# Scaling a graph network's weights behind the degree count, and keeping rows less their mean while targets are counted

## The chip, the cores and the metric

One NeuronCore of one Trainium2 chip runs the whole program. The metric is the device time of one execution in microseconds (us). Of the kernel before three runs gave 2714.63, 2714.74 and 2718.73 us; the median is 2714.74 us.

## The reference, cut to what matters

Four layers follow each other on a graph of 6250 nodes (256 features) and some 106,000 edges. The change lies in the preparation of the first, a three-step graph convolution on the layer-normalised rows:

```python
x = x + _L0_gnn_ref(_layernorm(x, axis=-1), edge_index, L0_gnn_W1, ...)
x = x + _L0_ffn_ref(_layernorm(x, axis=-1)[None], ...)[0]
x = x + _L1_gnn_ref(_layernorm(x, axis=-1), edge_index, ...)
x = x + _L1_ffn_ref(_layernorm(x, axis=-1)[None], ...)[0]

def _gcn_layer(h_in, W, b, src, dst, norm, deg_inv, n):
    h = h_in @ W
    msg = h[src] * norm[:, None]
    agg = jax.ops.segment_sum(msg, dst, num_segments=n)
    return agg + h * deg_inv[:, None] + b

deg = jax.ops.segment_sum(jnp.ones(src.shape[0], x.dtype), dst, num_segments=n) + 1.0
dinv_sqrt = jax.lax.rsqrt(deg)
```

## The kernel before

The kernel is hand-written for the five engines: each stage is a block in which every engine has its own list of instructions, and semaphores tie the lists together. At a stage's end all engines meet at a barrier. Nodes are cut into 49 tiles of 128 rows. Two stages are touched.

**Loading and counting** (`load_and_count`). SP loads the edges' targets (`dst`, L239, L240), then all rows of `x` in one transfer and a tail (L243, L245), then sources and zeros for a later stage. ACT's queue loads the weights w1, w2, w3 and biases (L353 to L358). DVE first waits for all six of these (`w_landed`), squares w1 (L150), and takes part in making a power of two per column, `power`, from the column sums that PE makes (L305, sums in PSUM bank 0). It scales b1 and w1 by it (L162, L164); PE turns `power` (L310), and DVE scales w2 by its inverse (L167, L170). Only then does DVE wait for the targets and split them into high and low digits (L173 to L177). The degrees are counted by matmuls of one-hot matrices: DVE makes a pair of one-hot buffers for 16 chunks of edges (`put`, L187), PE multiplies them (L315, L322, L327), in 52 groups over two buffers. Behind the counting come small steps between PE and DVE: totals (L333, L204), places (L334, L338, L206), group sizes (L336), row places (L340, L342), first places (L345), which DVE turns into list and row indices (L208 to L220), and the scale of every row (L224 to L234). Meanwhile ACT, once all of `x` has landed, goes through the 49 tiles with three steps at lags 0, 1 and 2: the sum of each row (L364), minus the mean (L370), and the sum of squares of the row less its mean (L375). `tile_loop` writes this as 14 tiles in line and a loop behind them. The root of the degrees, turned by PE (L349), goes to DRAM (L257) before the stage ends.

**Preparing** (`prepare`). POOL loads 10 edge lists and 22 row lists with indirect transfers (L501, L510). Per tile DVE makes normalised, scaled rows in a ring (L528), ACT keeps their high half as f16 (L585), DVE the rest (L533), and SP stores the tile to the table (L618). DVE splits list 0 behind tile 2 and the nine others behind tile 20 (L541 to L551), in buffers that lie in the memory of `agg`; PE turns the digits (L606), ACT keeps them (L589). Behind the last tile DVE waits for the row lists and works them out (L563 to L579). The next stage (`sum_edges`, tag e1) starts behind the barrier and gathers rows from the table.

## Time and profile before

| | |
|---|---|
| median of three runs | 2714.74 us |
| the profiled execution's own time | 2719.97 us |
| its span (first to last instruction) | 2718.3 us |
| busy over the span: PE, DVE, POOL, ACT | 84%, 58%, 53%, 38% |
| loading and counting, up to the barrier | about 0 to 130 us |
| preparing, up to the barrier | about 131 to 184 us |

The profile is of one execution. Its times count from the start of the span. A line such as L187 is the line of the kernel before. An idle time in brackets is that of the engine just ahead of the instruction, with what ended it.

### The profile page before, as it was taken

The page shows a single profiled execution, that of the slowest core. Times are in us where ns is not written, and L with a number is a line of the kernel's source. Part 1 is how long each engine was busy: PE and PEld are TensorE (multiplying, and loading weights), DVE is VectorE, ACT ScalarE, POOL GpSimd, SP SyncE. Part 2 cuts the span into 40 slices and gives each one's busy share as a digit, 9 for nine tenths or more (in the row PEclk, how much of TensorE's full clock was granted, in tenths as well). Part 3 has the DMA queues.
Part 4 walks back from the last instruction along what each step waited for, and adds up shares of the span by engine and source line. Part 5 has one row for each costly group of instructions (what it writes and reads, how often), then busy time and mean ns, then how long its engine had stood idle before and what let it go on. Part 6 is the DMA issues. An engine that isn't in the chain of part 4 may idle for free. (4 is left out here: it accounts for less than half of the span.)

```text
span 2718.3 us, 41490 instructions
## 1 busy us (share of the span) xinstructions
PE 2277.3 (84%) x14122; PEld 1641.4 (60%) x14122; DVE 1575.0 (58%) x2963; ACT 1045.5 (38%) x2553; POOL 1437.3 (53%) x1573
## 2 busy tenths in 40 slices
PE   6726999999985999999889996799986540899996
PEld 5714666666662555555545554699964530799996
DVE  7797999999984111111111108566686871577776
ACT  5144555555540011010100003455566540666663
POOL 1066777777704767777376644011102737266666
PEclk9997999999997999999999998899988555899998
DMA  7046888888835666666389973100013321332210
GB/s 241 9 147 230 304 314 310 308 297 303 283 123 204 215 200 207 214 200 206 116 281 301 297 252 98 36 0 0 0 35 90 108 60 55 96 97 67 87 34 3
DMA packets 241309, 436.87 MB, mean 161 GB/s; under 512 B 40982, under 2 KB 202024, under 8 KB 235895
## 3 DMA queue, kind: packets, MB, share of 16 engines
q1 hardware_dynamic: 179448, 241.32, 27.6%
q0 software_dynamic: 54688, 128.21, 15.1%
q10 hardware_dynamic: 7008, 65.21, 6.2%
q8 instruction: 95, 1.56, 0.2%
q14 instruction: 70, 0.57, 0.1%
HBM read 330.07 MB, written 116.37 MB: 164 GB/s over the span
## 5 line engine op out<-in xcount | busy, mean ns | idle before, releaser
L869 POOL DMA_INDIRECT e_row_ring<-table,row_source x620 | 594.1, 958 | 266.9 <-issue 225.8
L1424 POOL DMA_INDIRECT e_row_ring<-table,row_source x360 | 344.9, 958 | 230.3 <-issue 190.4
L973 PE MATMUL ps<-e_counts,x 128*128 128x512 f16 (+1 forms) x1372 | 400.9, 374 | 12.1 <-DMA e_counts<-counts 11.5
L1546 PE MATMUL ps<-e_counts,x 128*128 128x512 f16 (+1 forms) x1568 | 390.8, 374 | 18.6 <-DMA e_counts<-counts 16.8
L813 ACT CAST e_staging<-ps 128x392 f16<-128x392 f32 x640 | 307.9, 487 | 249.1 <-PE ps L964 227.1
L907 DVE TENSOR_TENSOR e_hot_hi<-digits,ps 128x1568 f16<-128x1568 f16 x160 | 284.8, 1780 | 0.0
L964 PEld LDWEIGHTS ps<-e_hot_hi,e_hot_lo 128*128 128x128 f16 x1280 | 178.6, 146 | 139.2 <-ACT e_staging L813 27.0
L973 PE MATMUL ps<-e_counts,agg 128*128 128x512 f16 x980 | 234.8, 381 | 16.2 <-DMA e_counts<-counts 16.2
L964 PE MATMUL ps<-e_hot_hi,e_hot_lo 128*128 128x196 f16 x1280 | 219.4, 258 | 19.8 <-DVE e_hot_hi L907 14.2
L1546 PEld LDWEIGHTS ps<-e_counts,x 128*128 128x128 f16 x1568 | 152.9, 98 | 134.3 <-DMA e_counts<-counts 17.2
L904 DVE TENSOR_TENSOR e_hot_lo<-digits,ps 128x1024 f16<-128x1024 f16 x160 | 194.8, 1217 | 53.1 <-PE ps L964 52.0
L1008 PE MATMUL ps<-e_row_ring,e_row_hot 128*128 128x256 f16 (+1 forms) x1240 | 211.0, 262 | 7.5 <-DMA e_row_ring<-table,row_source 7.5
L894 DVE TENSOR_TENSOR e_row_hot<-row_place,ps 128x1280 f16<-128x1280 f16 x62 | 91.8, 1483 | 211.0 <-PE ps L1008 210.7
L1456 DVE TENSOR_TENSOR e_row_hot<-row_place,ps 128x1280 f16<-128x1280 f16 x36 | 53.5, 1487 | 266.4 <-PE ps L1574 256.6
L1982 POOL TENSOR_TENSOR x<-x,beta 128x256 f32 (+1 forms) x49 | 38.7, 817 | 266.8 <-DVE agg L2031 266.8
L1008 PEld LDWEIGHTS ps<-e_row_ring,e_row_hot 128*128 128x128 f16 x1240 | 119.6, 99 | 77.4 <-DMA e_row_ring<-table,row_source 10.2
L973 PEld LDWEIGHTS ps<-e_counts,x 128*128 128x128 f16 x1372 | 130.3, 98 | 22.2 <-DMA e_counts<-counts 12.0
L1902 PE MATMUL ps<-exp_w_hi,exp_hid_lo 128*128 128x256 f32 x512 | 143.4, 280 | 0.0
L1902 PE MATMUL ps<-exp_w_hi,exp_hid_hi 128*128 128x256 f32 x512 | 142.7, 279 | 0.0
L1902 PE MATMUL ps<-exp_w_lo,exp_hid_hi 128*128 128x256 f32 x512 | 142.6, 278 | 0.0
L973 PEld LDWEIGHTS ps<-e_counts,agg 128*128 128x128 f16 x980 | 88.3, 98 | 89.8 <-DMA e_counts<-counts 17.4
L1574 PE MATMUL ps<-e_row_ring,e_row_hot 128*128 128x256 f16 x720 | 137.4, 273 | 1.2 <-DMA e_row_ring<-table,row_source 1.2
(423 smaller groups left out, 5036.7 us busy)
## 6 DMA issues: line engine op xcount, KB each, us to landing
e_counts<-counts SPq DMA_DIRECT2D x161, 896.0 KB
counts<-e_staging ACTq DMA_DIRECT2D x40, 1568.0 KB
exp_w<-in_ffn_w SPq DMA_DIRECT2D x16, 1024.0 KB
e_row_ring<-table,row_source POOLq DMA_INDIRECT x980
table<-x SPq DMA_DIRECT2D x98, 128.0 KB, 1.9
e_counts<-counts SPq DMA_DIRECT2D x14, 672.0 KB
x<-slots SPq DMA_DIRECT2D x64, 130.0 KB, 5.2
heads_table<-proj_out SPq DMA_DIRECT2D x49, 130.0 KB, 3.0
```

The costliest lines, as they stand in the source:

```text
L813: nc.scalar.copy(staging[:, t % STAGING, :, at * cell:(at + 1) * cell] .rearrange("p h (g d) -> p h g d", g=2), pair_ps(n).rearrange("p (g ...
L869: nc.gpsimd.indirect_dma_start(out=row_ring[:, x % (row_groups * G), :], out_offset=None, in_=table[:, :], in_offset=bass.IndirectOffsetOn ...
L894: nc.vector.tensor_tensor(row_hot[:, n % 2, :, :], m.row_place[:, listed(n // 2), first:first + half_tile].unsqueeze(2) .to_broadcast([P, ...
L904: nc.vector.tensor_tensor(hot_lo[:, i % HOT_SETS, :, :], m.digits[:, 0, at].unsqueeze(1).to_broadcast([P, P, HOT_SET]), scale_ps(P).unsque ...
L907: nc.vector.tensor_tensor(hot_hi[:, i % HOT_SETS, :, :], m.digits[:, 1, at].unsqueeze(2).to_broadcast([P, HOT_SET, W]), scale_ps(W).unsque ...
L964: mm = nc.tensor.matmul(pair_ps(n)[:, side * W:(side + 1) * W], hot_lo[:, i % HOT_SETS, :, j], hot_hi[:, i % HOT_SETS, j, :], start=True, ...
L973: mm = nc.tensor.matmul(block_ps(b, k), own[:, h, half_of(k, half)], ring[:, n % S, 0:tiles_of(b), h % L, :], start=(h == 0 and half == 0) ...
L1008: mm = nc.tensor.matmul(row_ps(i), row_hot[:, x // half_tile % 2, c % half_tile, :], row_ring[:, x % (row_groups * G), half * width:(half ...
L1424: nc.gpsimd.indirect_dma_start(out=row_ring[:, x % (row_groups * G), :], out_offset=None, in_=table[:, :], in_offset=bass.IndirectOffsetOn ...
L1546: mm = nc.tensor.matmul(block_ps(b, k), m.h[:, h, half_of(k, half)], ring[:, n % S, 0:tiles_of(b), h % L, :], start=(h == 0 and half == 0) ...
L1574: mm = nc.tensor.matmul(row_ps(), row_hot[:, x // half_tile % 2, c % half_tile, :], row_ring[:, x % (row_groups * G), half * D:(half + 1) ...
L1902: last = nc.tensor.matmul(out, left[i], right[j], start=start and n == 0, stop=stop and n == 2, skip_group_check=True)
```

## The change

In `load_and_count` the weights' block moves on DVE from ahead of the targets to behind the last one-hot buffer: the squares (now L180, L181) ahead of the degrees' eviction, the rest between the small steps that follow. On PE the column sums (now L327, in bank 7) follow the last counting matmul, and the turning of `power` (now L342, in bank 2) follows the places. `x` is loaded in seven groups of seven tiles, each with its own semaphore. ACT works group by group: seven row sums, one instruction for minus the mean of seven tiles, then the rows less their mean are written to `agg` (now L379), and their squares are summed from there (now L383). In `prepare` the ring is gone: ACT makes the high half of a tile from `agg` times the row's scale (now L577), DVE the low half in one instruction (now L529). The lists' buffers move to a tensor of their own, `scratch`. The diff, with hunks cut where lines only move:

```diff
@@ -122,8 +123,9 @@
-        scrap, minus_mean = buf("scrap", [P, TILE_RING, D]), buf("minus_mean", [P, TILE_RING])
-        summed, centred, squared = ctx.sem("summed"), ctx.sem("centred"), ctx.sem("squared")
+        scrap, minus_mean = buf("scrap", [P, 2, TILE_RING, D]), buf("minus_mean", [P, m.tiles])
+        summed, centred, shifted, squared = ctx.sem("summed"), ctx.sem("centred"), ctx.sem("shifted"), ctx.sem("squared")
+        rows_landed = [ctx.sem(f"x_landed{i}") for i in range(ceil_div(m.tiles, TILE_RING))]
...
@@ -145,29 +147,6 @@
-
-            dve.wait_ge(m.w_landed, 16 * 6)
-            nc.vector.tensor_tensor(square[:], m.w1[:], m.w1[:], ALU.mult).then_inc(w_squared, 1)
-            link(nc.vector.tensor_tensor(b_square[:], m.b1[:], m.b1[:], ALU.mult))
-            dve.wait_ge(w_summed, 1)
-            link(nc.vector.scalar_tensor_tensor(bound[:], m.ps[:, 0, 0:D], float(D), b_square[:], ALU.mult, ALU.max))
...
-            nc.vector.tensor_scalar(power[:].bitcast(I32), power_i[:], 23, None,
-                                    ALU.logical_shift_left).then_inc(w_squared, 1)
-            dve.wait_ge(w_squared, 2)
-            nc.vector.tensor_tensor(m.b1[:], m.b1[:], power[:], ALU.mult)
-            for k in range(DK):
-                nc.vector.scalar_tensor_tensor(m.w1[:, k, :], m.w1[:, k, :], 1.0 / ROW_SCALE, power[:],
-                                               ALU.mult, ALU.mult)
-            dve.wait_ge(w_spread, 1)
-            link(nc.vector.tensor_scalar(inverse[:].bitcast(I32), m.ps[:, 1:1 + DK, 0:1].rearrange("p k o -> p (k o)")
-                                         .bitcast(I32), -1.0, float(254 << 23), ALU.mult, ALU.add))
-            for k in range(DK):
-                link(nc.vector.tensor_scalar(m.w2[:, k, :], m.w2[:, k, :], inverse[:, k:k + 1], None, ALU.mult))
 
             dve.wait_ge(targets_landed, 32)
@@ -197,13 +176,37 @@
                 for h in range(2):
                     dve.wait_ge(group_used, g * 2 + (1 + h))
                     put(g * 2 + (2 + h), h)
+            dve.wait_ge(m.w_landed, 16 * 6)
+            nc.vector.tensor_tensor(square[:], m.w1[:], m.w1[:], ALU.mult).then_inc(w_squared, 1)
+            nc.vector.tensor_tensor(b_square[:], m.b1[:], m.b1[:], ALU.mult).then_inc(b_squared, 1)
             dve.wait_ge(group_used, groups)
             nc.vector.tensor_copy(count[:, 0:m.tiles], deg_ps).then_inc(deg_done, 1)
             nc.vector.tensor_scalar(deg[:], deg_ps, 1.0, None, ALU.add).then_inc(deg_done, 1)
             dve.wait_ge(tiles_summed, 1)
             nc.vector.tensor_copy(tile_total[0:m.tiles, :], total_ps.to_broadcast([m.tiles, P])).then_inc(totals_kept, 1)
+            dve.wait_ge(w_summed, 1)
+            dve.wait_ge(b_squared, 1)
+            link(nc.vector.scalar_tensor_tensor(bound[:], m.ps[:, 7, 0:D], float(D), b_square[:], ALU.mult, ALU.max))
...
+            nc.vector.tensor_scalar(power[:].bitcast(I32), power_i[:], 23, None,
+                                    ALU.logical_shift_left).then_inc(w_squared, 1)
             dve.wait_ge(placed, 1)
             nc.vector.tensor_copy(places[:, 0:m.tiles], places_ps).then_inc(places_kept, 1)
+            dve.wait_ge(w_squared, 2)
+            nc.vector.tensor_tensor(m.b1[:], m.b1[:], power[:], ALU.mult)
+            for k in range(DK):
+                nc.vector.scalar_tensor_tensor(m.w1[:, k, :], m.w1[:, k, :], 1.0 / ROW_SCALE, power[:],
+                                               ALU.mult, ALU.mult)
+            dve.wait_ge(w_spread, 1)
+            link(nc.vector.tensor_scalar(inverse[:].bitcast(I32),
+                                         m.ps[:, 2, 0:DK * P].rearrange("p (k n) -> p k n", k=DK)[:, :, 0]
+                                         .bitcast(I32), -1.0, float(254 << 23), ALU.mult, ALU.add))
+            for k in range(DK):
+                nc.vector.tensor_scalar(m.w2[:, k, :], m.w2[:, k, :], inverse[:, k:k + 1], None, ALU.mult)
             dve.wait_ge(grouped, 1)
             nc.vector.tensor_copy(first_i[:], first_ps).then_inc(first_made, 1)
...
@@ -220,7 +223,6 @@
             nc.vector.tensor_tensor(m.row_index[:], row_i[:], row_step[:], ALU.add)
 
             dve.wait_ge(squared, m.tiles)
-            nc.vector.tensor_scalar(m.mean[:], sums[:], 1.0 / D, None, ALU.mult)
             nc.vector.tensor_scalar(veps[:], squares[:], 1.0 / D, EPS, ALU.mult, ALU.add).then_inc(veps_done, 1)
...
@@ -240,9 +242,11 @@
             sp.wait_ge(pads_zero, 3)
-            sp.dma_start(m.x[:, 0:m.full_tiles, :],
-                         a["x"][0:n_main, :].rearrange("(t p) d -> p t d", p=P)).then_inc(m.x_landed, 16)
-            sp.dma_start(m.x[0:m.tail_nodes, m.full_tiles, :], a["x"][n_main:m.nodes, :]).then_inc(m.x_landed, 16)
+            for g in range(len(rows_landed)):
+                lo, hi = g * TILE_RING, min((g + 1) * TILE_RING, m.full_tiles)
+                sp.dma_start(m.x[:, lo:hi, :],
+                             a["x"][lo * P:hi * P, :].rearrange("(t p) d -> p t d", p=P)).then_inc(rows_landed[g], 16)
+            sp.dma_start(m.x[0:m.tail_nodes, m.full_tiles, :], a["x"][n_main:m.nodes, :]).then_inc(rows_landed[-1], 16)
             sp.dma_start(m.src[:, 0:m.full_chunks], a["src_main"]).then_inc(sources_landed, 16)
...
@@ -299,17 +303,6 @@
 
         @block.tensor
         def _(pe):
-            pe.wait_ge(w_squared, 1)
-            pe.wait_ge(ones_made, 1)
-            for k in range(DK):
-                last = nc.tensor.matmul(m.ps[:, 0, 0:D], m.ones[:], square[:, k, :], start=(k == 0), stop=(k == DK - 1))
-            last.then_inc(w_summed, 1)
-            pe.wait_ge(w_squared, 2)
-            pe.wait_ge(ident_made, 1)
-            for k in range(DK):
-                last = nc.tensor.transpose(m.ps[:, 1 + k, 0:P], power[:, k * P:(k + 1) * P], m.ident[:])
-            last.then_inc(w_spread, 1)
@@ -328,6 +321,11 @@
                                       stop=(j == GROUP - 1), skip_group_check=True)
             mm.then_inc(group_used, 1)
 
+            pe.wait_ge(w_squared, 1)
+            pe.wait_ge(ones_made, 1)
+            for k in range(DK):
+                last = nc.tensor.matmul(m.ps[:, 7, 0:D], m.ones[:], square[:, k, :], start=(k == 0), stop=(k == DK - 1))
+            last.then_inc(w_summed, 1)
             pe.wait_ge(deg_done, 1)
             pe.wait_ge(matrices_made, 1 + 2 * Q)
             nc.tensor.matmul(total_ps, count[:, 0:m.tiles], m.ones[:, 0:1], start=True, stop=True).then_inc(tiles_summed, 1)
@@ -337,6 +335,12 @@
             pe.wait_ge(totals_kept, 1)
             nc.tensor.matmul(places_ps, tile_total[0:m.tiles, :], m.before[0:m.tiles, 0:m.tiles], start=False, stop=True,
                              skip_group_check=True).then_inc(placed, 1)
+            pe.wait_ge(w_squared, 2)
+            pe.wait_ge(deg_done, 2)
+            pe.wait_ge(ident_made, 1)
+            for k in range(DK):
+                last = nc.tensor.transpose(m.ps[:, 2, k * P:(k + 1) * P], power[:, k * P:(k + 1) * P], m.ident[:])
+            last.then_inc(w_spread, 1)
...
@@ -357,26 +361,27 @@
-            def sum_rows(t, j, again, round_):
-                if again:
-                    act.wait_ge(squared, t + (1 - TILE_RING))
-                    nc.scalar.nop(nofuse=True)
-                nc.scalar.activation(scrap[:, j, :], tile_of(m.x, t), ACT.Identity,
-                                     accum_out=sums[:, ds(t, 1)]).then_inc(summed, 1)
-
...
-                nc.scalar.mul(minus_mean[:, j:j + 1], sums[:, ds(t, 1)], -1.0 / D).then_inc(centred, 1)
...
-                nc.scalar.activation(scrap[:, j, :], tile_of(m.x, t), ACT.Square, bias=minus_mean[:, j:j + 1],
-                                     accum_out=squares[:, ds(t, 1)]).then_inc(squared, 1)
-
-            act.wait_ge(m.x_landed, 32)
-            tile_loop(act, m.tiles, [(0, sum_rows), (1, centre), (2, square_rows)])
+            R = TILE_RING
+            for g in range(len(rows_landed)):
+                group = range(g * R, min((g + 1) * R, m.tiles))
+                last_group = g == len(rows_landed) - 1
+                act.wait_ge(rows_landed[g], 32 if last_group else 16)
+                for t in group:
+                    if g:
+                        act.wait_ge(squared, t + 1 - R)
+                    nc.scalar.activation(scrap[:, 0, t % R, :], m.x[:, t, :], ACT.Identity,
+                                         accum_out=sums[:, t:t + 1]).then_inc(summed, 1)
+                act.wait_ge(summed, group[-1] + 1)
+                nc.scalar.mul(minus_mean[:, group[0]:group[-1] + 1], sums[:, group[0]:group[-1] + 1],
+                              -1.0 / D).then_inc(centred, 1)
+                act.wait_ge(centred, g + 1)
+                for t in group:
+                    nc.scalar.activation(m.agg_flat[:, t * D:(t + 1) * D], m.x[:, t, :], ACT.Identity,
+                                         bias=minus_mean[:, t:t + 1]).then_inc(shifted, 1)
+                for t in group:
+                    act.wait_ge(shifted, t + 1)
+                    nc.scalar.activation(scrap[:, 1, t % R, :], m.agg_flat[:, t * D:(t + 1) * D], ACT.Square,
+                                         accum_out=squares[:, t:t + 1]).then_inc(squared, 1)
             act.wait_ge(deg_done, 2)
             nc.scalar.activation(root[:], deg[:], ACT.Sqrt).then_inc(root_done, 1)
...
@@ -467,7 +472,7 @@
-        ring = buf("ring", [P, R, D])
+        scratch = buf("scratch", [P, 7 * G * P + GATHERED[0] * 2 * CHUNKS])
...
-        part = lambda i, n: m.agg_flat[:, i * G * P:(i + n) * G * P]
+        part = lambda i, n: scratch[:, i * G * P:(i + n) * G * P]
...
-        row_lists = m.agg_flat[:, 7 * G * P:7 * G * P + n_gathered * 2 * CHUNKS].bitcast(I32)\
+        row_lists = scratch[:, 7 * G * P:7 * G * P + n_gathered * 2 * CHUNKS].bitcast(I32)\
...
@@ -520,18 +524,10 @@
-            def rows(t):
-                j = t % R
-                if t >= R:
-                    dve.wait_ge(high_kept, t + 1 - R)
-                    dve.wait_ge(low_kept, t + 1 - R)
-                nc.vector.tensor_scalar(ring[:, j, :], m.x[:, t, :], m.mean[:, t:t + 1], m.scale[:, t:t + 1],
-                                        ALU.subtract, ALU.mult).then_inc(rows_ready, 1)
-
             def low_rows(t):
                 dve.wait_ge(high_kept, t + 1)
-                nc.vector.tensor_tensor(m.h[:, t, D:2 * D], ring[:, t % R, :], m.h[:, t, 0:D],
-                                        ALU.subtract).then_inc(low_kept, 1)
+                nc.vector.scalar_tensor_tensor(m.h[:, t, D:2 * D], m.agg_flat[:, t * D:(t + 1) * D], m.scale[:, t:t + 1],
+                                               m.h[:, t, 0:D], ALU.mult, ALU.subtract).then_inc(low_kept, 1)
...
@@ -552,12 +548,9 @@
 
             split_after = {2: 0, 20: 1}
             for t in range(m.tiles):
-                rows(t)
-                if t:
-                    low_rows(t - 1)
+                low_rows(t)
                 if t in split_after:
                     split_lists(split_after[t])
-            low_rows(m.tiles - 1)
             dve.wait_ge(rows_landed, 16 * n_gathered)
             dve.wait_ge(row_ids_made, 1)
             nc.vector.tensor_copy(m.row_source[:], row_lists[:, :, 0, :])
@@ -581,8 +574,8 @@
         @block.scalar
         def _(act):
             def keep_high(t):
-                act.wait_ge(rows_ready, t + 1)
-                nc.scalar.copy(m.h[:, t, 0:D], ring[:, t % R, :]).then_inc(high_kept, 1)
+                nc.scalar.activation(m.h[:, t, 0:D], m.agg_flat[:, t * D:(t + 1) * D], ACT.Identity,
+                                     scale=m.scale[:, t:t + 1]).then_inc(high_kept, 1)
 
             def keep_digits(g):
                 act.wait_ge(turned, g + 1)
```

Three places of the program's order, as printed. DVE, from its first instructions to the end of the loading stage's counting setup; before:

```order
L140 MEMSET zero 128x260
L150 TENSOR_TENSOR square<-w 128x512
L151 TENSOR_TENSOR b_square<-b 128x256
L153 SCALAR_TENSOR_TENSOR bound<-ps,b_square 128x256
L154 TENSOR_SCALAR bound<-bound 128x256
L155 TENSOR_SCALAR power_i<-bound 128x256
```

and now:

```order
L142 MEMSET zero 128x260
L152 TENSOR_SCALAR hi_i<-dst 128x832
L153 TENSOR_SCALAR lo_i<-dst 128x832
L155 CAST hi<-hi_i 128x832
L156 CAST lo<-lo_i 128x832
```

The digits of the targets are now DVE's first work behind its memsets. PE, behind the last group of counting; before:

```order
L327 MATMUL ps<-hot_hi,hot_lo 128x49 x16
L333 MATMUL ps<-ones,count 49x1
L334 MATMUL ps<-count,before 128x49
L336 MATMUL ps<-count,pick_all 128x10 x4
L338 MATMUL ps<-before,tile_total 128x49
L340 MATMUL ps<-count,ones 128x49
L342 MATMUL ps<-places,ones 128x22
L345 MATMUL ps<-places,pick_first 128x10 x4
```

and now:

```order
L320 MATMUL ps<-hot_hi,hot_lo 128x49 x16
L327 MATMUL ps<-square,ones 128x256 x2
L331 MATMUL ps<-ones,count 49x1
L332 MATMUL ps<-count,before 128x49
L334 MATMUL ps<-count,pick_all 128x10 x4
L336 MATMUL ps<-before,tile_total 128x49
L342 MATMUL ps<-ident,power 128x128 x2
L344 MATMUL ps<-count,ones 128x49
L346 MATMUL ps<-places,ones 128x22
L349 MATMUL ps<-places,pick_first 128x10 x4
```

Two column sums and two transposes have entered PE's chain of small steps. DVE in preparing; before, the first tiles around list 0 (the pair L528, L533 goes on to tile 48):

```order
L528 TENSOR_SCALAR prep_ring<-x,mean,scale 128x256 x2
L533 TENSOR_TENSOR x<-prep_ring,x 128x256
L528 TENSOR_SCALAR prep_ring<-x,mean,scale 128x256
L533 TENSOR_TENSOR x<-prep_ring,x 128x256
L541 TENSOR_SCALAR agg<-prep_lists 128x128
```

and now, from list 0's last step to the row lists:

```order
L547 TENSOR_REDUCE prep_misses<-prep_scratch 128x1
L529 SCALAR_TENSOR_TENSOR x<-agg,scale,x 128x256 x18
L537 TENSOR_SCALAR prep_scratch<-prep_lists 128x1152
L538 TENSOR_SCALAR prep_scratch<-prep_lists 128x1152
L539 TENSOR_SCALAR prep_scratch<-prep_lists 128x1152
L540 TENSOR_SCALAR prep_scratch<-prep_lists 128x1152
L541 TENSOR_TENSOR prep_scratch<-prep_scratch,group_id 128x1152
L543 SCALAR_TENSOR_TENSOR prep_scratch<-prep_scratch 128x1152
L545 TENSOR_TENSOR prep_scratch<-prep_scratch 128x1152
L547 TENSOR_REDUCE prep_misses<-prep_scratch 128x9
L529 SCALAR_TENSOR_TENSOR x<-agg,scale,x 128x256 x28
L556 COPY row_source<-prep_scratch 128x440
```

One instruction per tile is left on DVE, and the order of lists among tiles is as before.

## Rows read from the trace of the kernel before

**Rows 1.** Busy time by stretch: us, busy (count) of PE, PEld, DVE, ACT, POOL; PEclk; DMA; GB/s

```profile
19.30:119.80 100.50, 87.26 (x832) 79.89 (x832) 89.58 (x112) 49.76 (x246) 0.00 (x0) 1.00 0.35 108
...
130.60:178.00 47.40, 5.99 (x20) 3.30 (x20) 44.66 (x115) 22.27 (x59) 32.35 (x34) 1.00 0.57 167
```

**Rows 2.** DMA from 0 to 5 us: packets, MB, share by queue; KB, us to landing by issue

```profile
q1 hardware_dynamic: 164, 0.43, 24.7%
...
w<-in_gnn_w ACTq DMA_DIRECT2D x2, 256.0 KB, 4.6
```

**Rows 3.** Timeline, first 20 us: start, us, engine, line, tiles [idle before <-releaser]

```profile
12.01 0.69 DVE L150 TENSOR_TENSOR square<-w 128x512 f32<-128x512 f32 x1 [10.31 <-DMA b<-in_gnn_b]
...
12.76 2.07 PE L305 MATMUL ps<-square,ones 128*128 128x256 f32 x4 [12.76 <-DVE square L150]
...
17.39 0.69 PE L310 MATMUL ps<-ident,power 128*128 128x128 f32 x2 [2.56 <-DVE power L159]
...
19.35 0.59 DVE L173 TENSOR_SCALAR hi_i<-dst 128x832 int32<-128x832 int32 x1
```

**Rows 4.** Timeline behind the counting, 119 to 129 us, DVE and PE

```profile
119.83 0.21 DVE L201 COPY count<-ps 128x49 f32<-128x49 f32 x1 [1.84 <-PE ps L327]
...
120.09 0.33 PE L333 MATMUL ps<-ones,count 128*49 128x1 f32 x2 [0.30 <-DVE count L201]
...
126.24 0.17 DVE L208 CAST first_i<-ps 128x10 int32<-128x10 f32 x1 [2.74 <-PE ps L345]
```

**Rows 5.** PE groups (mean ns) at 1 to 124, 370 to 540, 826 to 860 us; its stretch

```profile
L340 PE MATMUL ps<-count,ones 128*128 128x49 f32 x2 | 0.7, 430 | 0.0
...
L1019 PE MATMUL ps<-ident,e_row_sum 128*128 128x128 f32 x14 | 2.7, 272 | 0.0
...
825.00:862.00 37.00, 8.25 (x22) 4.20 (x23) 16.18 (x51) 2.46 (x5) 15.35 (x16) 0.50 0.65 233
...
L1114 PE MATMUL ps<-n_w_abs,n_peaks 128*128 128x256 f32 x4 | 2.1, 674 | 0.8 <-DVE n_peaks L1172 0.8
```

**Rows 6.** ACT groups by line (busy us, mean ns), 0 to 200 us; and L1194 of the whole run

```profile
L375 ACT ACTIVATE scrap<-x,minus_mean 128x256 f32 (+1 forms) x49 | 24.3, 496 | 0.0
...
L364 ACT ACTIVATE scrap<-x 128x256 f32 (+1 forms) x49 | 19.8, 404 | 23.3 <-DMA x<-in_x 23.3
...
L370 ACT ACTIVATE minus_mean<-row_sums 128x1 f32 (+1 forms) x49 | 9.2, 187 | 0.0
...
L1194 ACT ACTIVATE x<-n_biased,dinv 128x256 f16<-128x256 f32 x49 | 24.9, 508 | 40.9 <-DVE n_biased L1136 40.9
```

**Rows 7.** Timeline of preparing, 130 to 179 us: POOL's list loads, DVE

```profile
131.40 1.15 POOL L501 DMA_INDIRECT prep_lists<-in_lists,list_index  x1 [123.68 <-POOLq L76]
...
134.81 0.31 DVE L541 TENSOR_SCALAR agg<-prep_lists 128x128 int32<-128x128 int32 x1 [2.22 <-DMA prep_lists<-in_lists,list_index]
...
148.52 1.34 DVE L541 TENSOR_SCALAR agg<-prep_lists 128x1152 int32<-128x1152 int32 x1
...
172.06 1.01 POOL L510 DMA_INDIRECT agg<-in_row_lists,row_index  x1 [0.30 <-issue]
...
177.98 0.38 DVE L563 COPY row_source<-agg 128x440 int32<-128x440 int32 x1
```

**Rows 8.** Timeline, 154 to 156 us, POOL and DVE; groups by line to 200 us

```profile
154.78 1.08 POOL L510 DMA_INDIRECT agg<-in_row_lists,row_index  x1 [0.30 <-issue]
155.06 1.36 DVE L547 SCALAR_TENSOR_TENSOR agg<-agg 128x1152 f32<-128x1152 f32 x1
...
L869 POOL DMA_INDIRECT e_row_ring<-table,row_source x12 | 11.5, 959 | 15.5 <-issue 15.2 <-PE ps L1008 0.3
...
L533 DVE TENSOR_TENSOR x<-prep_ring,x 128x256 f16<-128x256 f32 x49 | 20.3, 414 | 0.3 <-ACT x L585 0.2
```

**Rows 9.** PE group of counts times rows, at 233 to 257 us and at 262 to 286 us

```profile
L973 PE MATMUL ps<-e_counts,x 128*128 128x512 f16 x8 | 4.2, 630 | 11.5 <-DMA e_counts<-counts 11.5
...
L973 PE MATMUL ps<-e_counts,x 128*128 128x512 f16 x65 | 19.4, 378 | 0.0
```

More of the change, by code:

```diff
@@ L486, in prepare @@
         misses, seen, strays, stray = buf("misses", [P, G]), buf("seen", [P, G]), buf("strays", [P, G]), buf("stray", [P, 1])
-        rows_ready, high_kept, low_kept, turned, kept = (sem("rows"), sem("high_kept"), sem("low_kept"), sem("turned"),
-                                                         sem("kept"))
+        high_kept, low_kept, turned, kept = sem("high_kept"), sem("low_kept"), sem("turned"), sem("kept")
         lists_landed = [sem(f"lists_landed{i}") for i in range(len(parts))]
@@ L2903, in graph_network @@
         m.slots_zeroed = ctx.enter_context(nc.semaphore("slots_zeroed"))
-        m.x_landed, m.w_landed = (ctx.enter_context(nc.semaphore(name)) for name in ("x_landed", "w_landed"))
+        m.w_landed = ctx.enter_context(nc.semaphore("w_landed"))
         m.zero_made = ctx.enter_context(nc.semaphore("zero_made"))
```

17 lines of the change are left out of this document (6 added, 11 removed).

## The prediction

> **What bounds the kernel now.** I read the busy time by stretch first, then the timeline of the first 185 us, then groups by line for durations. The stretch of counting, 19.3 to 119.8 us, shows DVE at 89.58 and PE at 87.26 of 100.5 us, while ACT has 49.76 us of work there and POOL none [rows 1]: DVE and PE hand one-hot buffers to each other, and everything behind waits for the last one. That stretch could begin when the targets are there. Instead DVE stands still for 10.31 us until the last weight transfer lands at 12.01, then scales weights, and reaches the targets at 19.35 [rows 3]. The DMA view says where they were: by 5.0 us the SP queue (q1) has moved 0.43 MB, which is the 415 KB of targets, since they are first in it [rows 2].
>
> In preparing, DVE is busy for 44.66 of 47.4 us and ACT for 22.27 [rows 1]. POOL sends its 32 list loads next to that; the first goes at 131.40, the last at 172.06, and DVE asks for the last at 177.98, without idle time [rows 7]. So DVE bounds this stage, with POOL some 3 us behind it. From there on (stages up to 2718 us) the change touches nothing, and what is won or lost before 184 us should be carried to the end as it is.
>
> **The change, part by part**, against the profiled execution's 2719.97 us. It is 5.2 us above the median of the runs, 2714.74.
>
> *Start of counting.* L173 starts at 19.35 [rows 3]. It will start when both target transfers are complete. 0.43 MB is through at 5.0 [rows 2], which is the lower end; the upper end is 6.4, the 4.6 us from issue to landing of a weight transfer that went out beside it [rows 2] on top of an issue shortly before 2. I take 5.5, next to the lower end, since the bytes are seen through. That is 19.35 - 5.5 = **-13.85 us** (-14.3 to -12.9). All seven matrix and scaling steps of DVE leave this path, and the wait for weights as well. The 52 groups keep their pace: DVE and PE do what they did, and the transfers of x already ran beside the first of them.
>
> *Squares.* 0.69 us [rows 3] for L150 and about 0.4 for L151 now follow the last one-hot buffer. DVE waits 1.84 us there for PE [rows 4], so they cost nothing; without that cover they would cost 1.1.
>
> *Behind the counting.* Here PE is the path: L327 ends just ahead of 119.8, L333 starts at 120.09, and the last of the small steps releases DVE at 126.24 after 2.74 us of idle time [rows 4]. PE gets two things more. The four column-sum passes took 2.07 us [rows 3]; they stand ahead of L331 (L333 before) and replace its 0.30 us of idle time [rows 4], so +1.8. The two turnings of `power` took 0.69 [rows 3], so +0.7. Does `power` come in time? Its seven links on DVE took at most the 2.56 us that PE idled between sums and turning [rows 3]; behind the sums PE now has totals, places and sizes to do for about the 3 us from 120.09 to 123.29 - 0.1, so PE waits for it hardly. DVE's scaling of b1, w1 and w2, some 2.1 us, lies beside the turning, the row places and the first places on PE (over 3.5 us), so nothing. The mean (L223) goes: -0.1. Sum **+2.4**. Queued behind these steps on DVE are the list indices and so POOL's first list load: the whole stage end moves by the term. 
>
> *ACT while targets are counted.* Before: 49.76 us of work in this stretch [rows 1], begun 23.3 us late, when all of x had landed [rows 6]. Now per tile: a sum with read-out, 404 + 187 ns; the shift, with a pointer operand for the bias like L375, 496; the square without one, like L364, 404 + 187 [rows 6]. That is 1.68 us, less 0.09 of overlap for each of five instructions (as before, where five that add up to 1.46 us took 1.0 a tile), so 1.21, and 59 us for 49 tiles. Seven times 0.19 for minus the mean and at most 0.4 for waits on its own results make it 63. The first group lands at about 9.5, so ACT ends at about 73, and counting at 119.8 - 13.85 = 106. It costs nothing; it would if a tile took over 1.97 us. Loading x in seven pieces moves the same bytes behind the same targets: nothing.
>
> *Preparing.* DVE's 49 tiles lose L528, and ACT no longer waits for DVE. ACT now has a pointer operand in L577 (508 ns, as L1194 [rows 6], 0.41 with overlap), DVE one of L533's kind with two inputs (414 ns [rows 8], up to 0.48 with its pointer). List 0 still arrives 3.4 us after its load began [rows 7]. The nine others are issued by about 144.2 and landed at 146.4, so their split starts there rather than at 148.52 [rows 7]; eight steps of up to 1.34 us [rows 7] end it at about 157. ACT needs the digits for its tiles from 24 on: nine pairs of 0.68 and sixteen of 0.41 bring it to 169.5, DVE with it. Then the row lists are late next: the last load goes at 172.06, takes 1.01, and the first one landed 2.26 us behind its end (131.40 + 1.15 to 134.81) [rows 7], so 175.3 against DVE's 177.98: **-2.7**. Of the 16 us that L528 had, POOL lets through only these. Ends: 0 (POOL or the stores hold it longer) to -4.3 (POOL goes at 959 + 300 ns, as L869 beside other work [rows 8], rather than at 1.31 a load, 31 times: -1.6).
>
> Sum: -13.85 + 2.4 - 2.7 = **-14.15 us**. That gives 2705.8 for the profiled execution, and 2714.74 - 14.15 = **2700.6** for the median.
>
> **The rivals.**
>
> 1. *Only the start pays.* DVE and ACT come to 177.98 or the row lists land later under denser stores. For it: stores go out at twice their rate. Against it: 5.8 us of slack. 2700.6 + 2.7 = 2703.3. 0.10.
>
> 2. *DVE's two-input steps hold POOL.* A list load took 1.08 us beside L547, and 0.96 elsewhere [rows 8]. DVE's two-input instructions come denser now, beside some 18 of the 32 loads. If each such load waited for a whole instruction of 0.45 us, the last would land at 183.4: +5.4 where I have -2.7, so 2708.7. Against it: 1.36 us of L547 cost POOL only 0.12 [rows 8]. 0.05. The Trainium skill, SBUF — State Buffer, SBUF: two separate sides, states such a lock between DVE and GpSimd for the whole instruction; by it this rival would hold.
>
> 3. *The counting doesn't start with the targets*, because something else that I can't see is late (say 12 us, when weights land): 12 - 5.5 = 6.5 less, 2707.1. 0.05.
>
> 4. *ACT becomes the last.* Waiting for its own results at each shifted tile, over 1.97 us a tile; at 2.25 a tile it ends 14 us later, and the time is 2714. Against it: five instructions a tile took 1.0 us with two such waits. 0.03, no change.
>
> 5. *Slower: PE loses its clock in e1.* L973 took 630 ns near 240 us and 378 near 275 [rows 9]; each us at the slow pace loses 0.4. If the earlier start left PE at the lower clock for 49 us more of e1, where it is the bound, that would be 19.6 lost: 2720.2; it decides from 35 us on. For it: such stretches exist, and PE waits 11.5 us for counts in one of them [rows 9]. Against it: e1 has its order and work unchanged. 0.03.
>
> **How the numbers follow.** The forecast has 0.74. Ends of its terms and a scatter of the runs of some 2 us give 2697 to 2705; to hold 8 in 10 with rivals 1 and 3 I take 2696.5 to 2707.5. A measurement can tell 0.2%, or 5.4 us, from no change: above 2709.3 it is no longer faster. Forecast and rivals 1 to 3 are faster, 0.94, less 0.01 for chance; rival 4 and that, 0.04; rival 5, 0.03, rounded to 0.93, 0.04 and 0.03.
>
> **What would show it.** L152 at 5.0 to 6.4 us; the last counting matmul near 106; `first_i` 8.9 us behind it instead of 6.4; ACT's last square near 73; POOL's last list load near 160.7 (172.06 - 11.4), with DVE idle before L556 until about 164; the rest of the program 14 us early. I am wrong if DVE is busy up to L556, if ACT's squares go on past 106, if POOL's loads spread beyond 1.4 us each, or if e1 shows a longer stretch at half clock.

## The result, and the profile after

The changed kernel takes **2703.36 us** in the median (5 runs, 2702.97 to 2704.24) against 2715.57 before (5 runs next to them, 2714.63 to 2718.73): ratio **0.9951**, 95% interval 0.9939 to 0.9963, so 13.3 us less (10.0 to 16.6). The forecast was 2700.6 and -14.15 us, with 2696.5 to 2707.5 as its range. The profiled execution of the changed kernel took 2702.97 us, with a span of 2701.3.

Timeline of the changed kernel from 5 to 12 us, POOL, DVE and PE:

```profile
5.47 0.29 POOL L290 TENSOR_SCALAR_AFFINE_SELECT pick_first<-pick_first 128x128 f32<-128x128 f32 x1
5.49 0.71 DVE L152 TENSOR_SCALAR hi_i<-dst 128x832 int32<-128x832 int32 x1 [3.79 <-DMA dst<-in_dst_tail]
5.71 0.64 POOL L293 TENSOR_SCALAR_AFFINE_SELECT pick_all<-pick_all 128x128 f32<-128x128 f32 x1
6.12 0.67 DVE L153 TENSOR_SCALAR lo_i<-dst 128x832 int32<-128x832 int32 x1
6.31 0.63 POOL L290 TENSOR_SCALAR_AFFINE_SELECT pick_first<-pick_first 128x128 f32<-128x128 f32 x1
...
7.64 3.58 POOL L298 TENSOR_SCALAR_AFFINE_SELECT pick_all<-pick_all 128x128 f32<-128x128 f32 x4
...
11.13 1.76 PE L308 MATMUL ps<-hot_hi,hot_lo 128*128 128x49 bf16 x16 [11.13 <-DVE hot_hi L166]
```

DVE now waits for the targets alone, 3.79 us, and begins at 5.49 instead of 19.35 [rows 3]. But L152 takes 0.71 us, where the same step took 0.59, and GpSimd's selects beside it 0.64 instead of 0.29 (the one at 5.47). The selects at 5.71 and 6.31 end at 6.35 and 6.94, 0.15 us behind the ends of L152 (6.20) and L153 (6.79): each waits for the step beside it. From DVE's first step to PE's first counting matmul it is 5.64 us; before it was 5.22 (19.35 to 24.57).

Timeline of the changed kernel behind the counting, PE and DVE:

```profile
104.57 1.76 PE L320 MATMUL ps<-hot_hi,hot_lo 128*128 128x49 bf16 x16
106.14 2.01 PE L327 MATMUL ps<-square,ones 128*128 128x256 f32 x4
108.08 0.33 PE L331 MATMUL ps<-ones,count 128*49 128x1 f32 x2
...
110.74 0.29 DVE L195 TENSOR_SCALAR power<-power_i 128x256 int32<-128x256 int32 x1
...
111.17 0.69 PE L342 MATMUL ps<-ident,power 128*128 128x128 f32 x2
111.66 0.50 PE L344 MATMUL ps<-count,ones 128*128 128x49 f32 x2
...
114.55 0.17 DVE L211 CAST first_i<-ps 128x10 int32<-128x10 f32 x1 [1.34 <-PE ps L349]
```

The sums took 2.01 us and the two transposes 0.69, as at the kernel's start [rows 3]. `power` was done at 111.03, ahead of PE's turning of it. `first_i` comes 8.22 us behind the end of counting (106.33) against 6.45 before [rows 4].

ScalarE's last square, then its table load and the root, in the same timeline:

```profile
72.44 0.42 ACT L383 ACTIVATE scrap<-agg 128x256 f32<-128x256 f32 x1
...
72.97 1.28 ACT L386 ACT_TABLE_LOAD   x1
106.72 0.25 ACT L386 ACTIVATE root<-deg 128x49 f32<-128x49 f32 x1 [32.46 <-DVE deg L184]
```

ScalarE was done 32 us before it was needed. Preparing, POOL and DVE:

```profile
119.70 1.23 POOL L505 DMA_INDIRECT prep_lists<-in_lists,list_index  x1 [108.37 <-issue]
...
148.42 1.27 POOL L514 DMA_INDIRECT prep_scratch<-in_row_lists,row_index  x1 [0.30 <-issue]
150.00 0.96 POOL L514 DMA_INDIRECT prep_scratch<-in_row_lists,row_index  x1 [0.30 <-issue]
...
151.65 6.44 DVE L529 SCALAR_TENSOR_TENSOR x<-agg,scale,x 128x256 f16<-128x256 f32 x16 [0.18 <-ACT x L577]
...
160.62 0.95 POOL L514 DMA_INDIRECT prep_scratch<-in_row_lists,row_index  x1 [0.30 <-issue]
...
163.17 0.39 DVE L556 COPY row_source<-prep_scratch 128x440 int32<-128x440 int32 x1 [5.08 <-DMA prep_scratch<-in_row_lists,row_index]
```

DVE ended its last tile at 158.09 and then stood for 5.08 us, released by the transfer of the row lists: what bounds the stage has changed from DVE to POOL. The stretches, columns as in [rows 1]: counting, preparing, and the 20.8 us behind it:

```profile
5.40:106.40 101.00, 88.15 (x833) 80.20 (x834) 91.67 (x114) 62.66 (x254) 5.86 (x10) 1.00 0.49 152
119.50:163.20 43.70, 4.93 (x20) 3.56 (x20) 32.20 (x66) 21.91 (x58) 32.56 (x34) 0.87 0.62 188
163.20:184.00 20.80, 8.48 (x40) 5.29 (x41) 17.75 (x24) 4.89 (x12) 10.51 (x11) 0.50 0.22 63
```

In preparing DVE fell from 44.66 to 32.20 us, and ACT and POOL kept their work [rows 1].

Where the two profiled executions part, start to start: -13.86 us at the first step on the targets, -13.47 at the last counting matmuls, -11.69 at `first_i`, -11.70 at POOL's first list load, **-14.81** at the row sources and at the first step of the edge-summing stage (L905, 169.88 against 184.69), -15.40 at the first matmul on counts, -17.40 at the first matmul of the node update (752.09), -16.01 at the experts, -17.00 at the end. The change explains -14.81. What makes the other 2.2 us behind it isn't shown; differences of that size stand between other kernels too, as the experiments show.

### The profile page after: what moved, and what is told of

Same layout as the page of the kernel before. It is cut to its first block and busy times, and to the rows that moved or that the text cites. A ratio compares the mean times of both kernels' runs of the same rounds, so it can differ in the third digit from the quotient of the medians.

```text
span 2701.3 us, 41172 instructions
## 1 busy us (share of the span) xinstructions
PE 2274.4 (84%) x14122; PEld 1639.7 (61%) x14122; DVE 1564.6 (58%) x2913; ACT 1057.2 (39%) x2560; POOL 1435.7 (53%) x1573
```

## The experiments

Every kernel ran next to the kernel before, in five rounds (e8 in six, e2 in eleven). From each trace the table gives the start of POOL's first list load, of the row-source copy, and the shift of the edge-summing stage's first step against before (184.69), beside the ratio and the time that it makes of before's median in the same session (2717.53, 2717.06 or 2718.48).

| kernel | first load | row sources | stage shift | ratio [95%] | by ratio |
|---|---|---|---|---|---|
| changed | 119.70 | 163.17 | -14.81 | 0.9951 [0.9939, 0.9963] | -13.3 |
| e1 weights only | 119.76 | 166.34 | -11.65 | 0.9943 [0.9930, 0.9957] | -15.5 |
| e2 rows only | 131.55 | 175.02 | -2.97 | 0.9991 [0.9982, 1.0000] | -2.4 |
| e3 late weights | 117.64 | 161.63 | -16.33 | 0.9939 [0.9926, 0.9953] | -16.6 |
| e4 8 steps, SBUF | 119.69 | 163.97 | -14.02 | 0.9950 [0.9936, 0.9964] | -13.6 |
| e5 3 loads early | 115.10 | 161.98 | -16.02 | 0.9941 [0.9928, 0.9955] | -16.0 |
| e6 = e3 + e5 | 113.53 | 162.10 | -15.89 | 0.9947 [0.9933, 0.9960] | -14.4 |
| e7 8 steps, PSUM | 119.60 | 163.95 | -14.05 | 0.9949 [0.9935, 0.9962] | -13.9 |
| e8 25 steps, SBUF | 119.46 | 169.62 | -8.36 | 0.9969 [0.9957, 0.9981] | -8.4 |
| e9 selects held | 119.59 | 164.49 | -13.49 | 0.9954 [0.9940, 0.9968] | -12.5 |
| e10 = e9 + 2 early | 115.36 | 163.45 | -14.55 | 0.9948 [0.9935, 0.9962] | -14.1 |
| e11 = e3 + 2 early | 113.41 | 162.47 | -15.51 | 0.9941 [0.9928, 0.9955] | -16.0 |
| e12 delayed start | 123.46 | 168.26 | -9.72 | 0.9955 [0.9941, 0.9969] | -12.2 |

Summed over the 13 kernels the stage shifts make 167.4 us and the times by ratio 169.0, and from kernel to kernel the time by ratio rises by 0.92 us for each us of shift (a straight line through the 13 pairs): what is won before 185 us arrives at the end about one for one. All shifts are against one trace of the kernel before, so its own scatter is in all of them. No single pair shows the rule, since the intervals reach 2.4 to 3.8 us to either side.

**e1 and e2: one part of the change each.** e1 moves the weights and leaves rows and preparing as before; e2 does the reverse.

```diff
-            dve.wait_ge(m.w_landed, 16 * 6)
-            nc.vector.tensor_tensor(square[:], m.w1[:], m.w1[:], ALU.mult).then_inc(w_squared, 1)
...
             dve.wait_ge(targets_landed, 32)
...
+            dve.wait_ge(m.w_landed, 16 * 6)
+            nc.vector.tensor_tensor(square[:], m.w1[:], m.w1[:], ALU.mult).then_inc(w_squared, 1)
```

> Weights behind the counting alone, rows and preparing as before. Theory (start of counting pays, small steps behind it cost): hi_i at 5.5 us, first_i at about 114.5, POOL's first list load at 119.7, DVE bounds preparing as before, so the row lists are asked for at 177.98 - 11.7 = 166.3; 11 to 12 us less at the start of the edge sums and 9.5 to 12 us less in the median. Rival (ACT's rows become the last behind the counting): ACT still waits for all of x at 28.7 and ends at 77, so it would not be late here; if the time falls as much as with the full change, the rows' part gave nothing.

> Rows less their mean and one DVE step a row alone, the weights ahead of the counting as before. Theory (POOL's list loads let only some 3 us of the 16 us of DVE work through): hi_i at 19.35, POOL's first load at 131.3, DVE idle for about 5 us ahead of the row lists, which it gets at about 174.9; 3.1 us less at the start of the edge sums, 2 to 4 us less in the median. Rival (DVE's work was the bound by its whole amount): 10 us or more less. Rival (two-input steps hold POOL): the last list load later than 172.1, and no gain.

Medians 2703.98 and 2714.42 us. At the first step of the next stage e1 is 11.65 us early and e2 2.97; together 14.62, and the whole change has 14.81. So the parts add, and the weights carry four fifths. e1's ratio reads 3.9 us better than its trace, at the edge of its interval, and e1 is no faster than the whole change in a way that these runs could tell. Preparing alone (row sources less first load) takes 46.58 us in e1, as before (177.98 - 131.40), 43.47 in e2 and in the changed kernel.

**e3: the weights later still**, in preparing, where DVE was seen idle; sums and transposes of PE go with them.

```diff
@@ load stage, DVE and PE: squares, bound, power, scaling, sums, transposes removed
-            dve.wait_ge(m.w_landed, 16 * 6)
...
@@ prepare, DVE
                 low_rows(t)
+                if t == 20:
+                    dve.wait_ge(m.w_landed, 16 * 6)
+                    nc.vector.tensor_tensor(square[:], m.w1[:], m.w1[:], ALU.mult).then_inc(w_squared, 1)
...
+            dve.wait_ge(w_summed, 1)
...
             dve.wait_ge(rows_landed, 16 * n_gathered)
```

> The changed kernel, with the weights' squares behind row 20 in preparing and the rest of their scaling behind the last row, where DVE idled 2.7 and 5.1 us. Theory: the column sums and transposes leave PE's chain behind the counting, so first_i comes 6.4 us behind the last counting matmul instead of 8.2, and everything after is 1.8 us earlier; DVE's added 5.5 us fit into the two idle stretches within about 0.5 us. So 1.3 to 1.8 us less than the changed kernel, about 13.5 to 14 us less than before in the median. Rival: the waits between DVE and PE add up behind the last row to more than the 5.1 us, and the gain is lost.

`first_i` starts at 112.77 instead of 114.55, so the term behind the counting is worth 1.78 us as it stood, and all of it goes when the weights go. DVE has them done at 160.55 and still waits for the lists:

```profile
161.63 0.39 DVE L541 COPY row_source<-prep_scratch 128x440 int32<-128x440 int32 x1 [1.07 <-DMA prep_scratch<-in_row_lists,row_index]
```

The median is 2702.56, 0.8 us under the changed kernel in another session; a gain of the stage's 1.5 us is too small to be told.

**e4, e7 and e8: work put into DVE's idle time** ahead of the row-source copy. The edit of e4; e8 has 25 instead of 8, e7 copies from PSUM.

```diff
+            for _ in range(8):
+                link(nc.vector.tensor_tensor(filler[:], m.b2[:], m.b2[:], ALU.mult))
             dve.wait_ge(rows_landed, 16 * n_gathered)
```

```diff
+            for _ in range(8):
+                link(nc.vector.tensor_copy(filler[:], m.ps[:, 7, 0:D]))
```

> The changed kernel with 8 more linked steps of 128x256 on DVE (about 3.7 us) behind the last row of preparing, where it idled 5.08 us for the row lists. Theory (POOL's list loads bound preparing): no change, L556's counterpart at 163.2 and the time within 0.5 us of the changed kernel. Rival (DVE or the stores bound it): 3.7 us more.

> The changed kernel with 8 linked copies of 128x256 from PSUM to SBUF on VectorE in the idle time ahead of the copy of the row sources: as many steps as e4's, but with one input that is not in SBUF. Theory (e4's 0.8 us came from VectorE's two-input SBUF steps, which stretched three of GpSimd's last loads from 0.95 to 1.06 to 1.16 us and some before): the loads keep 0.95 us each, the copy starts at 163.2 us, and the time is that of the changed kernel, 2702 to 2704 us. Rival (the steps' mere presence or a code fetch on VectorE moved GpSimd): the copy starts at 164.0 us again as in e4.

> As e4 with 25 filler steps of 0.45 us instead of 8: 11.3 us behind 158.1 us, where 5.1 us are idle. Theory: VectorE ends them at 169.4 us and is now the bound: the copy starts 6.2 us later than in the changed kernel, 169.4 us, and the time grows by 6 us to 2709 us. Rival (some later wait hides what the preparing stage loses, so that its end is not on the path): the copy starts late, and the time stays below 2705 us.

Medians 2705.48, 2704.15 and 2708.13. In e4 3.62 us of work cost 0.80 at the row sources. In e8 11.44 us of work started at 158.15 and cost 6.45; nothing is waited for behind it, so DVE is the bound there:

```profile
158.15 11.44 DVE L556 TENSOR_TENSOR prep_filler<-b 128x256 f32<-128x256 f32 x25
169.62 0.39 DVE L559 COPY row_source<-prep_scratch 128x440 int32<-128x440 int32 x1
```

That brackets the slack: 3.62 us of work are free but for what they do to POOL, and 5.08 are all there is. My reason for e4's 0.80 was half right. POOL's last loads, in e4 and then in e7:

```profile
160.13 1.07 POOL L515 DMA_INDIRECT prep_scratch<-in_row_lists,row_index  x1 [0.30 <-issue]
161.51 1.06 POOL L515 DMA_INDIRECT prep_scratch<-in_row_lists,row_index  x1 [0.30 <-issue]
```

```profile
142.07 1.55 POOL L515 DMA_INDIRECT prep_scratch<-in_row_lists,row_index  x1 [0.30 <-issue]
143.93 1.10 POOL L515 DMA_INDIRECT prep_scratch<-in_row_lists,row_index  x1 [0.30 <-issue]
...
160.12 0.95 POOL L515 DMA_INDIRECT prep_scratch<-in_row_lists,row_index  x1 [0.30 <-issue]
161.38 0.96 POOL L515 DMA_INDIRECT prep_scratch<-in_row_lists,row_index  x1 [0.30 <-issue]
```

Beside filler from SBUF three loads took 1.16, 1.07 and 1.06 us, beside filler from PSUM 0.95 and 0.96: that part held, and is worth 0.4 us. Yet e7's copy starts at 163.95 too, not at 163.2, since earlier loads grew before any filler ran: the one at 142.07 took 1.55 (the one at 141.78 in the changed kernel 1.10). The loads' lengths hang on how they fall among DVE's steps, and the expectation had taken them as fixed. How, the traces show. DVE and POOL in the kernel before, in the changed kernel, and in e11 (below), at the same two-input step of 128x1152:

```profile
153.67 1.36 DVE L545 TENSOR_TENSOR agg<-agg,group_id 128x1152 f32<-128x1152 int32 x1
154.78 1.08 POOL L510 DMA_INDIRECT agg<-in_row_lists,row_index  x1 [0.30 <-issue]
```

```profile
140.69 1.36 DVE L541 TENSOR_TENSOR prep_scratch<-prep_scratch,group_id 128x1152 f32<-128x1152 int32 x1
141.78 1.10 POOL L514 DMA_INDIRECT prep_scratch<-in_row_lists,row_index  x1 [0.30 <-issue]
```

```profile
137.90 1.36 DVE L508 TENSOR_TENSOR prep_scratch<-prep_scratch,group_id 128x1152 f32<-128x1152 int32 x1
138.01 2.07 POOL L481 DMA_INDIRECT prep_scratch<-in_row_lists,row_index  x1 [0.30 <-issue]
```

Each load ends 0.82 or 0.83 us behind the end of the step that ran when it began. The later it begins in that step, the shorter it is: 0.11 us into it 2.07 us (e11), 0.46 into it 1.73 (e6), 0.63 into it 1.55 (e7), 0.78 into it 1.41 (e4), 1.09 into it 1.10 (changed). So the load waits for the end of the step, and is not slowed in proportion.

**e5, e6: list loads in the load stage.** If POOL is the bound, three loads taken off its row should give 3.8 us.

```diff
@@ load stage, POOL, behind its last iota (first_made: counted by DVE's L214 too)
+            pool.wait_ge(first_made, 2)
+            for g in range(3):
+                nc.gpsimd.indirect_dma_start(
+                    out=m.lists[:, g, :, :].rearrange("p k n -> p (k n)"), out_offset=None, in_=a["lists"][:, :],
+                    in_offset=bass.IndirectOffsetOnAxis(ap=m.list_index[:, g:g + 1], axis=0))\
+                    .then_inc(m.lists_landed[0 if g == 0 else 1], 16)
@@ prepare, POOL
-                for g in range(lo, hi):
+                for g in range(max(lo, 3), hi):
```

> The changed kernel with one difference: GpSimd issues the first 3 of the 32 list loads in the load stage, right behind the indexes they read (near 115.0 us), and the other 29 where all 32 were. Theory (the 32 loads, one after another on GpSimd at 1.26 us from one to the next, end the preparing stage; VectorE has ended its 49 low halves at 158.1 us): the copy of the row sources starts 3 x 1.26 = 3.8 us earlier, at 159.4 us against 163.17, in the median 2699.6 us. Rival (VectorE or ScalarE is the bound, or the stage's barrier now waits for GpSimd's three loads): the copy starts within 1 us of 163.17 and the time stays at 2702 to 2704 us.

> The late weights of e3 and the early loads of e5 together. Theory: in e3 VectorE ended its weight steps at 160.55 us and the last list landed at 161.6; with the lists 3.8 us earlier VectorE is the one that ends last, so the copy starts at 160.6 us, about 1.2 us BEHIND e5 and 1.0 us ahead of e3; 2700.8 us. Rival (GpSimd is the bound in either): both gains add, the copy starts at 157.8 us, 2698.0 us.

Medians 2702.57 and 2702.43. The gain at the row sources was 1.19 us, not 3.8, and in e6 none over e3 (162.10 against 161.63). The timeline of e5, POOL, shows the third early load and the first of the other 29:

```profile
117.82 0.96 POOL L307 DMA_INDIRECT prep_lists<-in_lists,list_index  x1 [0.30 <-issue]
122.26 1.21 POOL L512 DMA_INDIRECT prep_lists<-in_lists,list_index  x1 [3.48 <-POOLq L76]
```

The end of the load stage (L76, where semaphores are cleared behind all engines) now comes 3.48 us behind POOL's last load, and all engines start preparing 2.56 us later: 3.78 - 2.56 = 1.22, the 1.19 seen. DVE again waited 5.01 us for the row lists, so POOL was the bound here too.

**e9: GpSimd's selects held** until the second pair of one-hots is made, **e10:** the same with 2 early loads, **e11:** e3 with 2.

```diff
             pool.wait_ge(zeroed, 4)
+            pool.wait_ge(hot_ready, 2)
```

> The changed kernel with one wait more: GpSimd does its 14 selects behind the second pair of one-hots, not beside VectorE's first steps on the targets. Theory (the two engines slowed each other from 5.5 to 9 us: 5.64 us from the first step on the targets to the first counting matmul, against 5.22 us before the change, when GpSimd had been done for long): 5.2 us again, the first counting matmul starts at 10.7 us instead of 11.13, and what follows is 0.4 us earlier; too little for the medians, 2702 to 2704 us. Rival (the 0.4 us come from the transfers of the nodes' rows that now land at the same time): 11.1 us again. A third way: the selects now slow VectorE's one-hots, and the counting ends later than 106.3 us.

> e9 and 2 of the 32 list loads issued in the load stage (e5 had 3, and the stage's end waited for the third). Theory: the two loads end at 117.1 us, ahead of what ended the stage without them (near 118 us), so the first of the other 30 starts at 119.3 us and the copy of the row sources 0.4 + 2 x 1.26 = 2.9 us earlier than in the changed kernel, 160.3 us; VectorE, done at 157.8 us, still waits for the lists. 2700.4 us in the median. Rival (any load in the load stage moves the stage's end by as much, as 2.6 us went in e5): the copy at 162 us or later, 2702 us.

> The late weights of e3 with 2 of the 32 loads in the load stage. Theory: the loads end at 115.6 us and the stage is not held; the lists have landed at 159.2 us, but VectorE ends its weight steps at 160.55 us only and is the last to end: the copy starts at 160.6 us, 1.0 us ahead of e3's 161.63, and no wait for a transfer stands ahead of it. 2701.5 us. Rival (the loads slow VectorE or hold the stage): 161.6 us or later, still behind a transfer.

Medians 2706.77, 2704.01 and 2701.93. The timeline of e9 shows VectorE's first step and the first counting matmul; further down, POOL in preparing:

```profile
5.62 0.59 DVE L152 TENSOR_SCALAR hi_i<-dst 128x832 int32<-128x832 int32 x1 [3.93 <-DMA dst<-in_dst_tail]
...
10.84 1.77 PE L309 MATMUL ps<-hot_hi,hot_lo 128*128 128x49 bf16 x16 [10.84 <-DVE hot_hi L166]
...
149.07 2.07 POOL L515 DMA_INDIRECT prep_scratch<-in_row_lists,row_index  x1 [0.31 <-issue]
```

0.59 and 5.22 us again: the 0.42 us at the start were the two engines slowing each other, not the transfers. It won nothing, as the third way said: the last 16 counting matmuls start 0.16 us later than in the changed kernel. From the first group to the last it took 93.89 us, where it took 93.44, with the selects now beside the one-hots. e10 and e11 missed: POOL's first load in preparing started at 121.40 and 119.28, 3.62 and 3.45 us behind the last early one, so even two loads hold the stage, by 1.81 us against e9 (119.59) and 1.64 against e3 (117.64); the rival was right. Each kernel then also had a load of 2.07 us, and e11 a second, where the changed kernel's longest is 1.27. In e11 DVE ended at 159.86 and waited for the lists once more, so the bound by VectorE that e6 and e11 were to show was never reached.

**e12: the start delayed** by six linked fills ahead of the first step on the targets.

```diff
             dve.wait_ge(targets_landed, 32)
+            for _ in range(6):
+                link(nc.vector.memset(square[:], 0.0))
```

> The changed kernel with 6 linked fills of 128x512 on VectorE ahead of its first step on the targets, about 0.6 us each: 3.6 us more. Theory (counting is on the path from its first step and the path has no slack up to the preparing stage's end): the first counting matmul, the first group's index, the first list load and the copy of the row sources all come as much later as the first step on the targets, 3.6 us, and the time is 2707.0 us. Rival (something else, as the weights or ScalarE's sums, holds the counting's end): the shift is under 2 us by the first list load, and the time is under 2705 us.

Median 2708.60 us (2701.06 to 2710.15). The first step is 4.06 us later, and the counting 3.69, the first load 3.76: one for one, less the 0.37 us by which POOL's selects were out of the way (5.22 us to the first matmul again). The row sources are 5.09 later: the loads' row took 42.88 us for 41.88, with one load of 2.07 us in it, and the copy waited longer behind the last one. By the ratio 1.1 us of the gain is gone instead of 5.1; its interval, 8.4 to 16.0 us of gain, holds the trace's 9.7.

## Why the prediction held, and where it missed

- *Start of counting, -13.85.* DVE began at 5.49, for 5.5 said; the targets were what it waited for. But the "52 groups keep their pace" left out the 5 us ahead of them, where POOL still had selects to do: 0.42 us lost (e9, e12), so -13.47 at the counting's end.
- *Behind the counting, +2.4*, measured +1.77: **over-sized by 0.6**. The four sums took 2.01 us, as taken, but start 0.19 us ahead of the counting's modelled end and move L331 by 1.45, not 1.8; the transposes move L344 by 0.49 of their 0.69, since the next pass starts inside them. DVE's scaling, the squares and the wait for `power` cost nothing, as said. e3 takes the term away whole: 1.78.
- *Clock in the sums.* Four passes took 2.01 us, as at the kernel's start (2.07) and as L1114's four in the stretch with a granted clock of 0.50 (2.1 us, [rows 5]). The row of 430 ns decided rightly: PE was at the lower level, 1.2 GHz. The column's 1.00 is no measurement there. The trace of the changed kernel has its first record of the clock at 148.4 us, that of the kernel before at 196.7, and the column prints 1.00 where there is none. L599's passes, from 143.5 to 148.3 us and from 148.6 to 151.7, which lies in the first record (of 1.00):

```profile
L599 PE MATMUL ps<-ident,prep_scratch 128*128 128x128 f32 x16 | 3.8, 421 | 19.3 <-DVE prep_scratch L545 19.3
...
L599 PE MATMUL ps<-ident,prep_scratch 128*128 128x128 f32 x2 | 0.4, 302 | 0.0
```

They go from 421 to 302 ns, the last of them to 273. The rule in the Trainium skill (TensorE: Matmul & The Clock Gate, Part 1), a busy array at 2.4 GHz, would have given 1.05 us for the sums; the measurement decides against it here. Why the level was low right behind 95 us of counting no run shows.
- *ScalarE.* Last square near 73 said, 72.95 seen. Rival 4 is out.
- *Preparing, -2.7*, measured -3.11 (43.47 for 46.58). The bound moved from DVE to POOL, the last load went at 160.62 (160.7 said), and the copy at 163.17 for 163.85 said: the last load took 0.95 us and landed 1.60 behind its end, where 1.01 and 2.26 were taken from the first. Rival 1 (no gain here) is out by e2.
- *Rival 2 (DVE holds POOL)* is the one that has something: the mechanism exists, and costs 0.2 us more than before in the changed kernel (its loads' row takes 41.88 us for 41.66) and up to 1.8 more (43.42 in e9). The row against it was misread: the load at 154.78, which took 0.12 us more beside L547, ends 0.83 us behind the end of L545 at 155.03. It waited for the last 0.25 us of that step and began ahead of L547, so it says nothing of what a whole step costs. The rival's price, a whole step for each of 18 loads, did not come either: in the changed kernel nine loads took 1.00 us or more, and each waited for the rest of a step at most, but for the first. That the sum came out was luck in this term: the loads of the changed kernel fell well among DVE's steps.
- *Rivals 3 and 5.* The counting starts with the targets. From the first step of edge summing to the first matmul on counts it is 66.88 us (67.47 before): no longer stretch of slow PE.

The sum in the trace is -14.81 us where -14.15 was said: the start gave 0.4 less, the steps behind the counting and preparing 0.6 and 0.4 more. The ratio's interval, 10.0 to 16.6 us less, holds it; the medians differ by 12.2. The forecast of 2700.6 is 2.8 us low. Of this 0.8 is before's median, 2715.57 in the five runs next to the changed kernel's and not 2714.74; the other 2.0 lie within the interval, and what makes them isn't shown. Behind 185 us the stretch to the first matmul on counts was 66.9 to 67.5 us in ten traces and 68.5 to 70.8 in four (e2, e7, e10, e12). What decides it isn't shown. Of the profiled pair's extra 2.2 us at the end 0.6 lie in that stretch.

## What to carry to other kernels

Look at what the first step on the longest chain waits for: four fifths of this gain came from letting 0.43 MB of targets start their work ahead of weights that nobody needed for 700 us. When a change unloads the engine that bounds a stage, price the next one: here DVE's busy time fell by 12.5 us and POOL let 3.1 us through. Read what a load waits for from several loads and where they begin in the step beside them; one duration says little. Before hoisting a software DMA over a stage's end, read how long that end takes behind a DMA; here it cost 1.6 us or more for two loads.

## What the runs showed of the hardware

- *GpSimd's indirect loads wait for VectorE's two-input steps from SBUF.* Alone, beside copies from PSUM (e7), or beside one-input steps of 128x1152 (L538 to L540), one takes 0.95 or 0.96 us. Beside two-input steps some take longer. In the fourteen traces 156 loads of preparing behind each kernel's first take 1.00 us or more, and all of them end 0.82 to 0.84 us behind the end of a VectorE step: 151 behind the step that ran when they began, 5 behind a later one of a run without a gap, as the 2.07 us in e9 (a run of 128x256 steps). In 150 cases it was a two-input step, in six (e5, e6, e8, e10, e11) a short one-input step. A load that begins with the step, or just ahead of it, is not held (0.95 us in e5, where a load began at 139.54 and the step at 139.53). The same 32 loads so took 41.66 to 43.42 us from first to last, by where they fell. The Trainium skill (SBUF — State Buffer, SBUF: two separate sides) states that a VectorE step with two SBUF inputs or in a two-port mode, and a GpSimd step, hold a shared port pair exclusively, the other blocking fully. The loads agree with it, and so does the start of counting, where each select ended 0.15 us behind the end of DVE's step of 128x832. DVE's 0.71 us for 0.59 there can be the same the other way round, since its step began at 5.49 beside a select that ran to 5.76; that part is argued and not shown. Why each kernel's first load of the stage takes 1.15 to 1.25 us isn't shown.
- *A stage's end comes 3.5 us behind GpSimd's last indirect load* (3.48, 3.62, 3.57 and 3.45 us in e5, e10, e6 and e11), and 2.96 us behind VectorE's last step at 116.74 where GpSimd had long been done.
